# Layer norm, adjacency product and projection on one core: two more chunks per pass by the seven-product scheme

## The diff under test

- FAST has eight pairs in place of six, (1, 3, 5, 7, 8, 10, 12, 13). Two times two fast chunks now stand next to each other; there the sums of the second are made after the low part of the first one's S.
- T holds three blocks for each fast pair. T4 gets a place of its own in three rotating buffers, and its high and low parts are written over B12 in V, once pass 0 has used that block.
- Two matmuls of the identity stand between the first transposes and the first product with W1.
- The product with W1 waits for h's high part only, does the products with it first, and waits for the low part before the others.
- The low part of h for pair 3 is made behind the low part of chunk 2, one step earlier on VectorE than before.

```diff
--- before.py
+++ after.py
@@ -14,6 +14,7 @@
 XRING = 3
 EPS = 1e-5
 WARMUP = 10
+WARM_GAP = 2
 
 
 A22, A11, A12, A21 = range(4)
@@ -27,7 +28,7 @@
 
 
 
-FAST = (1, 3, 6, 8, 11, 13)
+FAST = (1, 3, 5, 7, 8, 10, 12, 13)
 
 
 def pass_of(c):
@@ -88,15 +89,16 @@
 
 
         V = sb("V", [P, 2, STEPS, 2, F], f32r)
-        T = sb("T", [P, len(FAST), 2, 4, P], f32r)
+
+        T = sb("T", [P, len(FAST), 2, 3, P], f32r)
         raw = sb("raw", [P, 3, 4, G])
         aH = sb("aH", [P, 3, 4, G], f32r)
         aL = sb("aL", [P, 3, 4, G], f32r)
         res = sb("res", [P, 4, G])
         bias_s = sb("bias_s", [P, FH])
         ident = sb("ident", [P, P])
-        eps = sb("eps", [P, 1])
-        warm = sb("warm", [P, 1])
+        scalars = sb("scalars", [P, 2])
+        eps, warm = scalars[:, 0:1], scalars[:, 1:2]
         bn = sb("bn", [P, 2, 2, 6])
         mv = sb("mv", [P, 2, 2, 2])
         sd = sb("sd", [P, 2, 2])
@@ -118,7 +120,8 @@
             hH = vb("hH", [P, 2, FH, 2 * P], f32r)
             hL = vb("hL", [P, 2, FH, 2 * P], f32r)
             vf = vb("vf", [P, 2, 2, F])
-            Tf = vb("Tf", [P, 4, P])
+            Tf = vb("Tf", [P, 3, P])
+            T4f = vb("T4f", [P, 3, P])
         raw3 = sb("raw3", [P, 4, G])
         aH3 = sb("aH3", [P, 4, G], f32r)
         aL3 = sb("aL3", [P, 4, G], f32r)
@@ -145,6 +148,7 @@
         vP_ready, vf_ready = sem("vP_ready"), sem("vf_ready")
         vH_ready, vL_ready = sem("vH_ready"), sem("vL_ready")
         tpart, tf_ready, tH_ready, tL_ready = sem("tpart"), sem("tf_ready"), sem("tH_ready"), sem("tL_ready")
+        t4H_ready, t4L_ready = sem("t4H_ready"), sem("t4L_ready")
         w1H_ready, w1L_ready = sem("w1H_ready"), sem("w1L_ready")
         w3H_ready, w3L_ready = sem("w3H_ready"), sem("w3L_ready")
         spart, s_ready = sem("spart"), sem("s_ready")
@@ -211,6 +215,7 @@
 
                     sp.wait_ge(vL_ready, PAIRS)
                     sp.wait_ge(tL_ready, len(FAST))
+                    sp.wait_ge(t4L_ready, len(FAST))
                 else:
 
                     sp.wait_ge(aL_ready, 2 * (first_group(before(c)) + 1))
@@ -253,12 +258,14 @@
                 pool.wait_ge(vf_ready, s + 1)
                 if n:
                     pool.wait_ge(tL_ready, n)
+                if n >= 3:
+                    pool.wait_ge(t4L_ready, n - 2)
                 nc.gpsimd.tensor_tensor(Tf[:, T1], b12, b11, ALU.subtract).then_inc(tpart, 1)
                 nc.gpsimd.tensor_tensor(Tf[:, T3], b22, b12, ALU.add).then_inc(tpart, 1)
                 pool.wait_ge(tpart, 3 * n + 1)
                 nc.gpsimd.tensor_tensor(Tf[:, T2], b22, Tf[:, T1], ALU.add).then_inc(tpart, 1)
                 pool.wait_ge(tpart, 3 * n + 3)
-                nc.gpsimd.tensor_tensor(Tf[:, T4], b21, Tf[:, T2], ALU.subtract).then_inc(tf_ready, 1)
+                nc.gpsimd.tensor_tensor(T4f[:, n % 3], b21, Tf[:, T2], ALU.subtract).then_inc(tf_ready, 1)
 
             pool.wait_ge(w3H_ready, 1)
             nc.gpsimd.tensor_tensor(V[:, :, PAIRS, 1, :], w3raw, V[:, :, PAIRS, 0, :].bitcast(f32), ALU.subtract)\
@@ -321,6 +328,13 @@
                 n = t_before(s)
                 act.wait_ge(tf_ready, n + 1)
                 nc.scalar.activation(T[:, n, 0], Tf[:], ACT.Copy).then_inc(tH_ready, 1)
+
+            def t4_high(s):
+                n = t_before(s)
+
+                act.wait_ge(summed, 4 * (s + 2))
+                act.wait_ge(tf_ready, n + 1)
+                nc.scalar.activation(V[:, 0, s, 0, P:F], T4f[:, n % 3], ACT.Copy).then_inc(t4H_ready, 1)
 
             def deviation(s):
                 act.wait_ge(mv_ready, s + 1)
@@ -357,6 +371,8 @@
                 a_high(t + 2)
                 if t + 1 in FAST:
                     t_high(t + 1)
+                if t - 2 in FAST:
+                    t4_high(t - 2)
                 if t + 4 < PAIRS:
                     deviation(t + 4)
             for c in range(PAIRS + 2, CHUNKS):
@@ -457,6 +473,12 @@
                 n = t_before(s)
                 dve.wait_ge(tH_ready, n + 1)
                 nc.vector.tensor_tensor(T[:, n, 1], Tf[:], T[:, n, 0].bitcast(f32), ALU.subtract).then_inc(tL_ready, 1)
+
+            def t4_low(s):
+                n = t_before(s)
+                dve.wait_ge(t4H_ready, n + 1)
+                nc.vector.tensor_tensor(V[:, 0, s, 1, P:F], T4f[:, n % 3], V[:, 0, s, 0, P:F].bitcast(f32),
+                                        ALU.subtract).then_inc(t4L_ready, 1)
 
             def bank_done(p, j):
                 dve.wait_ge(summed, 4 * first_group(p * STEPS + STEPS - 1) + j + 1)
@@ -516,26 +538,33 @@
                 if t + 4 < PAIRS:
                     moments(t + 4)
                 if 1 < t + 1 < PAIRS:
-                    if t + 2 < PAIRS:
+                    if t > 1 and t + 2 < PAIRS:
                         h_low(t + 2)
                     v_low(t + 1)
                 if t + 4 < PAIRS:
                     centre(t + 4)
                 if t < PAIRS - 1:
                     a_low(t + 2)
+                if t == 0:
+                    h_low(3)
                 if t + 1 in FAST:
                     t_low(t + 1)
+                if t - 2 in FAST:
+                    t4_low(t - 2)
                 if t + 2 < PAIRS:
                     v_full(t + 2)
                 if t + 4 < PAIRS:
                     invert(t + 4)
             for c in range(STEPS, CHUNKS):
 
-                if c + 1 < CHUNKS and fast(c + 1):
+                follows = c + 1 < CHUNKS and fast(c + 1)
+                if follows and not fast(c):
                     sums(c + 1)
                 a_low(c)
                 if fast(c):
                     s_low(c)
+                    if follows:
+                        sums(c + 1)
                 if c % STEPS == 0:
                     finish(pass_of(c) - 1)
                 if c % STEPS == STEPS - 1:
@@ -556,6 +585,8 @@
                 return V[:, kh, pair_of(c), 0, n], V[:, kh, pair_of(c), 1, n]
 
             def of_t(c, t):
+                if t == T4:
+                    return of_v(c, 0, 1)
                 n = t_before(pair_of(c))
                 return T[:, n, 0, t], T[:, n, 1, t]
 
@@ -639,7 +670,7 @@
 
             def project(s):
                 b = s % 2
-                pe.wait_ge(hL_ready, s + 1)
+                pe.wait_ge(hH_ready, s + 1)
                 if s == 0:
                     pe.wait_ge(w1L_ready, 1)
                 if s >= 2:
@@ -649,6 +680,9 @@
                     for f in range(FH):
                         nc.tensor.matmul(vP[b][:, k], hH[:, b, f, nodes], w1H[:, f, :], start=f == 0, stop=False)
                         nc.tensor.matmul(vP[b][:, k], hH[:, b, f, nodes], w1L[:, f, :], start=False, stop=False)
+                    if k == 0:
+                        pe.wait_ge(hL_ready, s + 1)
+                    for f in range(FH):
                         last = nc.tensor.matmul(vP[b][:, k], hL[:, b, f, nodes], w1H[:, f, :], start=False,
                                                 stop=f == FH - 1)
                 last.then_inc(vP_ready, 1)
@@ -657,6 +691,9 @@
             for _ in range(WARMUP):
                 nc.tensor.matmul(vP[1][:, 0, 0:P], ident[:], ident[:], start=True, stop=True)
             transpose(0)
+
+            for _ in range(WARM_GAP):
+                nc.tensor.matmul(vP[1][:, 0, 0:P], ident[:], ident[:], start=True, stop=True)
             project(0)
             pe.wait_ge(w3L_ready, 1)
             sum_half(0, 0)
@@ -680,6 +717,7 @@
 
                     pe.wait_ge(vf_ready, PAIRS)
                     pe.wait_ge(tL_ready, len(FAST))
+                    pe.wait_ge(t4L_ready, len(FAST))
                 if fast(c):
                     sum_fast(c)
                 elif c % STEPS == STEPS - 1:
```

## The computation

```python
def ref(input, adj, x, weight, bias):          # input = h
    support = jnp.concatenate((adj @ input, adj, x), axis=1)
    return support @ weight + bias

h = jnp.maximum(_layernorm(x, axis=-1), 0.0)   # x: 4096 x 256, adj: 4096 x 4096
out = x + ref(h, adj, L0_gnn_x, L0_gnn_weight, L0_gnn_bias)   # weight: (256 + 4096 + 256) x 256
```

## Where the time went without the edit

| | |
|---|---|
| median of 3 runs | 406.45 us (406.22 to 406.46) |
| profiled execution | 407.14 us, span 405.3 us |
| TensorE busy | 397.2 us (98%), granted clock 0.994 |
| VectorE busy | 319.8 us (79%) |
| ScalarE busy | 184.8 us (46%) |
| GpSimd busy | 43.1 us (11%) |
| DMA | 88.91 MB, mean 219 GB/s |
| chain that ended last | PE 95%, DVE 3%, issue 1%, DMA 1% |

### One profiled run, no edit

How to read it: one execution, slowest core, us unless ns; L and a number is a source line. 1 busy time by engine, 2 the same in 40 slices (tenths; PEclk the granted TensorE clock), 3 DMA queues, 4 the chain that set the end, 5 groups by cost and what they waited for, 6 DMA issues and landing times.

```text
span 405.3 us, 4834 instructions
## 1 busy us (share of the span) xinstructions
PE 397.2 (98%) x1854; PEld 330.5 (82%) x1854; DVE 319.8 (79%) x356; ACT 184.8 (46%) x148; POOL 43.1 (11%) x135
## 2 busy tenths in 40 slices
PE   6989999999999999999999999999999999999996
PEld 6878888888888888888888888888888888888884
DVE  4999789788666899788659998688659998688654
ACT  4554353543546555255553355454561455553520
POOL 3175231413400100000000100000000000000000
PEclk8999999999999999999999999999999999999999
DMA  7958565874625897557454797556544787455002
GB/s 252 419 191 306 185 258 184 297 274 155 233 105 209 323 361 268 202 206 279 134 197 133 277 362 264 205 196 223 197 158 163 284 342 278 145 196 209 0 0 104
DMA packets 16470, 88.91 MB, mean 219 GB/s; under 512 B 1856, under 2 KB 1856, under 8 KB 6976
## 3 DMA queue, kind: packets, MB, share of 16 engines
q1 hardware_dynamic: 15120, 80.48, 54.1%
q0 software_dynamic: 1040, 7.34, 4.4%
q10 hardware_dynamic: 288, 0.79, 0.7%
HBM read 84.41 MB, written 4.19 MB: 219 GB/s over the span
## 4 chain that ended last, share of the span: by engine, by line
PE 95%; DVE 3%; issue 1%; DMA 1%; ACT 0%; DVEq 0%
PE acc L548 29%; PE acc L549 29%; PE acc L552 29%; PE acc L650 2%; PE acc L652 2%; PE acc L651 2%; PE acc L636 2%; DMA X<-xn 1%; DVE bn L410 1%; DVE vf L447 0%; DVE xc L425 0%; DVE hL L434 0%; ACT hH L314 0%; DVE mv L419 0%; DVE res L487 0%
## 5 line engine op out<-in xcount | busy, mean ns | idle before, releaser
L548 PE MATMUL acc<-aH,V 128*128 128x512 f32 x454 | 179.3, 395 | 0.0
L549 PE MATMUL acc<-aH,V 128*128 128x512 f32 x454 | 177.6, 391 | 0.0
L392 DVE TENSOR_TENSOR aL<-raw,aH 128x2048 fp32r<-128x2048 f32 (+1 forms) x67 | 142.7, 2146 | 39.6 <-ACT aH L296 39.6
L296 ACT ACTIVATE aH<-raw 128x2048 fp32r<-128x2048 f32 (+1 forms) x67 | 120.6, 1802 | 106.6 <-PE acc L552 105.9
L552 PE MATMUL acc<-aL,V 128*128 128x512 f32 x454 | 129.7, 391 | 0.0
L552 PEld LDWEIGHTS acc<-aL,V 128*128 128x128 f32 x454 | 85.2, 188 | 18.5
L548 PEld LDWEIGHTS acc<-aH,V 128*128 128x128 f32 x454 | 85.6, 189 | 17.7
L549 PEld LDWEIGHTS acc<-aH,V 128*128 128x128 f32 x454 | 85.5, 188 | 17.3
L398 DVE TENSOR_TENSOR aL<-S,aH 128x2048 fp32r<-128x2048 f32 x18 | 41.2, 2290 | 9.5 <-ACT aH L300 9.5
L300 ACT ACTIVATE aH<-S 128x2048 fp32r<-128x2048 f32 x18 | 34.6, 1920 | 29.0 <-DVE S L386 16.4
L314 ACT ACTIVATE hH<-acc 128x512 fp32r<-128x512 f32 x16 | 9.6, 599 | 51.9 <-PE acc L636 51.8
(11 more groups left out here) (55 smaller groups left out, 258.8 us busy)
## 6 DMA issues: line engine op xcount, KB each, us to landing
raw<-adj SPq DMA_DIRECT2D x64, 1024.0 KB, 4.9
X<-xn SPq DMA_DIRECT2D x16, 256.0 KB, 5.1
w2s<-w SPq DMA_DIRECT2D x16, 256.0 KB, 2.7
res<-xt POOLq DMA_DIRECT2D x4, 1024.0 KB, 8.7
raw<-xg SPq DMA_DIRECT2D x3, 1024.0 KB, 4.8
out<-res POOLq DMA_DIRECT2D x3, 1024.0 KB, 5.6
out<-res SPq DMA_DIRECT2D x4, 256.0 KB, 2.5
raw<-xg ACTq DMA_DIRECT2D x1, 512.0 KB, 6.8
```

Of the source, the lines that this page charges most:

```text
L296: nc.scalar.activation(high_of(g)[:, 0:blocks], raw_of(c)[:, 0:blocks], ACT.Copy).then_inc(aH_ready, 2)
L392: nc.vector.tensor_tensor(low_of(g)[:, 0:blocks], raw_of(c)[:, 0:blocks], high_of(g)[:, 0:blocks].bitcast(f32), ALU.subtract).then_inc(aL_ ...
L548: nc.tensor.matmul(acc[:, bank], weights[0], high_of(g)[:, b], start=first, stop=False)
L549: return nc.tensor.matmul(acc[:, bank], weights[1], high_of(g)[:, b], start=False, stop=False)
```

## Measured

Run time went down by 1.0%.

The changed kernel takes 401.98 us (median; 401.43 to 405.17) against 406.45 us before (406.04 to 407.71 in the same series). The ratio is 0.9895, with a 95% interval of 0.9876 to 0.9915: about 4.3 us less (4.5 us by the medians).

A forecast was written before the change was run, and what follows sets the result against it. Outside its first microseconds the kernel was taken as bound by TensorE's count of matmuls: 406.45 - 4.1 (passes) - 2.1 (start and second wait) + 0.2 (stalls) = 400.4 us, range 399.0 to 402.6.

The forecast's parts named there:

- the 0.2 us that small stalls were to cost: Whole kernel: small stalls may cost 0.2 us, added to the forecast time.
- The first term that was too large: Passes 1 to 3: 18 matmuls fewer at 0.228 us each take 4.1 us off TensorE's path.
- The second term that was too large: Start and second wait for hL: about 1 us survives at the start, the 1.18 us wait goes, together about 2.1 us.
- The wait for h's low part: TensorE at 30.22 us: the second wait for hL, 1.18 us, goes with the earlier h_low(3).
- The first product with W1: Start: beginning from hH takes about 0.7 us of TensorE's 1.41 us wait for hL.
- The two identity matmuls: Start: if these warm-up matmuls hold the clock, the 12 projections need about 1.3 us less.
- VectorE's backlog: Adjacent fast chunks: about 6.4 us of VectorE each against 4.8 us of TensorE, so two fall about 4 us behind.
- a lead of the ring: Ring of four filled by fast groups: low parts ready an estimated 7.5 us before use, so the lead should last.
- The rival case: Adjacent fast chunks, passes 1 to 3: no such lead, 12 us waiting less 4 us absorbed, 408.4 us; slower given 0.03.

## Review

### Why the prediction was right, and the two terms that it had too large

The prediction said 400.4 us (399.0 to 402.6); measured were 401.98 us, 4.3 us less than before by the ratio. It is in the range, with 1.6 us less gain than the likeliest case. Of these, 0.7 us are missing in the passes and about 1 us at the start, and the 0.2 us that small stalls were to cost did not come.

**Main cause.** Two more fast chunks in each of three passes take 18 matmuls of 512 columns from a TensorE that has no gap there. With only that part of the change, and the old start, the kernel took 403.09 us, 3.8 us less than before (ratio 0.9907). The three passes took 263.88 us in place of 267.28 us in the traces. The rest comes from the start: with the new start alone and the old six pairs the ratio to before was 0.9967, 1.3 us less.

**The first term that was too large: 4.1 us for the passes; the trace has 3.40 us.** The prediction counted 18 x 0.228 us and took the time of all other matmuls as unchanged. It did change. The change merged two small tensors and so moved the fourth ring buffer down by 32 bytes, from byte 201,728 of each partition, a multiple of 512, to 201,696. Matmuls whose moving operand lies there start 234.4 ns apart, where it was 232.9 ns; those of two other buffers are at 226.7 ns in both. With 32 bytes of padding, which put the buffer back, and nothing else changed, the passes took 263.12 us: 4.16 us less than before, which is what the count of matmuls says. The six old pairs with the moved buffer took 0.73 us more in the passes than the kernel before. So the missing 0.7 us is the address of a buffer, not VectorE.

**The second term that was too large: 2.1 us for the start.** Of the gain of 4.3 us the passes have 3.40 us, which leaves 0.9 us. With eight fast pairs in both, the kernel with the old start took 403.09 us and the one with the new start 401.98 us, 1.1 us less (0.5 us by the ratios). Only with six pairs is it some 2.0 us: 1.3 us in time, and 0.7 us that the passes lost to the moved buffer. So the start gave 0.5 to 2 us, and these launches do not say it more closely. The profiles have pass 0 ending 1.80 us earlier in the changed kernel (132.58 us against 134.38), but 0.95 us of that is not the change: with eight fast pairs, the old start and a clock of 1.00 pass 0 ended at 133.43 us. The parts of the start:

- The wait for h's low part, 1.18 us at 30.2 us, was to go with an earlier low part for pair 3. It is gone.
- The first product with W1 was to start some 0.7 us earlier, from h's high part. In the profiled run of the changed kernel it started later, at 8.28 us against 7.81. The timeline shows ScalarE waiting for the load of W3 before it gets to the high part of h:

```profile
7.11 0.63 ACT L354 ACTIVATE V<-raw 128x512 fp32r<-128x512 f32 x1 [1.52 <-DMA raw<-w]
7.64 0.58 ACT L321 ACTIVATE hH<-acc 128x512 fp32r<-128x512 f32 x1
...
8.28 0.38 PE L681 MATMUL acc<-w1H,hH 128*128 128x256 f32 x1 [0.99 <-ACT hH L321]
```

  Where the load came sooner, the product started sooner: at 7.33 us in the kernel with six pairs and the same start (pass 0 ended at 131.84 us), and at 7.16 us without the two identity matmuls (132.39 us). What starts from hH is only as early as ScalarE's order of work and this load let it be; the prediction had overlooked the load of W3.
- The two identity matmuls were to keep the clock up, worth up to 1.3 us in the 12 products with W1. The price is about right. At a clock of 0.50, in the profile before, these products took from 7.81 to 10.45 us, where the first product with V starts: 2.64 us. At 1.00, with eight fast pairs and the old start, they took 1.54 us, 1.1 us less. The ends of the two stretches, before and then with eight fast pairs and the old start:

```profile
7.81 0.48 PE L650 MATMUL acc<-w1H,hH 128*128 128x256 f32 x1 [1.41 <-DVE hL L434]
...
10.45 0.63 PE L548 MATMUL acc<-aH,V 128*128 128x512 f32 x1
```

```profile
8.09 0.39 PE L679 MATMUL acc<-w1H,hH 128*128 128x256 f32 x1 [1.41 <-DVE hL L450]
...
9.63 0.39 PE L575 MATMUL acc<-aH,V 128*128 128x512 f32 x1
```

  But most launches did not pay it. The profiled launch of the kernel before, 407.14 us, was one of those in which the clock fell. Of 20 others 7 have such a low mean clock (0.994 or 0.995; median 408.33 us), and 13 have 0.998 or more (median 406.39 us). The median of the kernel before is that of launches without the fall, so ending the fall could not shorten it by much. With the new start 1 launch of 34 is below 0.998. Which part of the start does this is not shown: it is 0 of 4 without the two matmuls and 0 of 4 with the whole old start and its wait of 1.4 us. Why the clock falls in some launches stays open.

**VectorE's backlog: right, with half the margin.** The prediction gave VectorE about 6.4 us for a fast chunk against 4.8 us of TensorE, had it fall 4 us behind over two in a row, and set against this a lead of the ring of 7.5 us: some 3.5 us were to be left. VectorE's busy time between 206 and 305 us went from 77.37 to 89.20 us. In pass 2 the lead for the sums of the second adjacent chunk went from 7.5 to 4.1 us, and for the plain chunk behind it from 7.5 to 1.9 us. So VectorE fell 5.6 us behind, and TensorE still waits nowhere in passes 1 to 3. The rival case, with about 2 us of waiting at each of the two places and 408.4 us, did not come.

### What to carry to other kernels

When an engine is full, its work is count times price. Look at the price by buffer, not only as a mean over a stretch: here the mean of 228 ns hid 226.7 and 233 ns, and 32 bytes less for small tensors elsewhere took back 0.7 us of 4.1. After any change to the list of tensors, compare the spacing of matmuls by the buffer that they read; a pad is free where memory is left (160 bytes gave 2.8 us in the passes, where the 18 matmuls less had given 3.4 us). And a backlog on a second engine costs nothing while the ring's lead at the tightest place, read from when a block is ready and when it is used, stays above zero; here the tightest place that the change made was the plain chunk behind the adjacent pair, with 1.9 us. A price that is read from one profiled launch, as that of the low clock here, counts in the median only if most launches pay it: compare the profiled launch with the others, in time and in mean clock.

### What the runs showed of the hardware

- The start address of a matmul's moving operand sets how fast float32r matmuls of 512 columns follow each other in this kernel. The fourth ring buffer's high and low parts were at 480, 0 or 128 bytes past a multiple of 512: 234.4, 232.8 and 226.7 ns between starts. The other three buffers, V and T all lie 128 bytes past. Moving the high part 8 KB down with offset 0 changed nothing (232.8 ns). Whether the offset itself or its being the same as the weights' matters was not tried, nor other offsets. The padding moves the loaded block and S by the same bytes; that the operand's address counts is read from which matmuls are slow.
- The slower spacing outlasts the group: the buffer that comes next in turn has 229.0, 227.8 and 226.7 ns in the three cases.
- The granted clock can fall to 0.50 (1.2 GHz of 2.4) at the same place in one launch and not in another. TensorE had done four transposes and sat idle for 1.41 us both in the kernel before (0.50 from 8 us to between 11 and 12 us) and in the kernel with eight fast pairs and the old start (1.00 throughout). The products of 256 columns then started 0.21 us apart in the one and 0.12 us in the other.
- The Trainium skill, "SBUF — State Buffer", section "Operand start alignment", has every start at a multiple of the element size as legal, and says that this is about legality and not speed. All three offsets here are legal by it; the runs put their difference in speed at up to 7.7 ns per matmul, 3.4%.
- The Trainium skill, "TensorE: Matmul & The Clock Gate", section "Wait — 56ns, not 53.3ns?", has 215.7 ns between starts of back-to-back matmuls of 512 columns at the full clock. With float32r operands and a weight load for each matmul this kernel's best spacing is 226.7 ns, at a granted clock of 1.00. What makes the 11 ns of difference was not tried.
